# Layer 4 of a four-layer graph network: the adjacency is turned by transposing transfers instead of TensorE and ScalarE

## The chip, the cores and the metric

One core of one Trainium2 chip runs the whole kernel. The metric is the device time of one execution in microseconds. Engines are named TensorE (PE in the profile; PEld is its weight load), VectorE (DVE), ScalarE (ACT), GpSimd (POOL) and SyncE (SP, which here only issues transfers).

## What is computed

Sixteen graphs of 512 nodes with 256 features pass through four layers that share one integer adjacency `adj` (0 or 1, symmetric, with ones on the diagonal). Layers 1 to 3 are attention layers. The change is in layer 4, a gated update of the nodes from their neighbours' mean:

```python
labels = jnp.arange(1, D + 1, dtype=adj.dtype)            # four labels
mask = (adj[None] == labels[:, None, None, None]).astype(dt)
weight = mask / (jnp.sum(mask, axis=-1, keepdims=True) + EPS)
agg = jnp.einsum('dbmn,bnh->bmdh', weight, hid).reshape(..., D * H)
out = jax.nn.relu(_linear(agg, Wd, bd))
r = jax.nn.sigmoid(_linear(out, Wri, bri) + _linear(hid, Wrh, brh))
z = jax.nn.sigmoid(_linear(out, Wzi, bzi) + _linear(hid, Wzh, bzh))
n = jnp.tanh(_linear(out, Wni, bni) + r * _linear(hid, Wnh, bnh))
out = (1.0 - z) * n + z * hid      # then a layer norm over the features
```

## The kernel before

Layer 4 is `gated_phase` (from L1616 on); it starts about 2193 us into the span and runs to the end. Work on a graph is cut into named steps, and for each engine `ORDERS_3` writes out the order of one round by hand. An entry `label.10+4` is step label, number 10, of the graph that is 4 rounds behind the round's own number; `work` walks through the rounds and leaves out graphs that don't exist. So the engines work on up to three graphs in one round, each strictly in its list's order. Buffers come in two sets, one for graphs of even number and one for odd (`STREAMS` is 2). Semaphores count the steps done for each graph, and a step begins with the waits for what it reads and overwrites.

The steps that matter here, for graph g:

- `loadadj` (SP, L1676): loads adj[g] as int32, 1 MB, when the cast of graph g-2 is done. `loadhid` (SP, L1679) loads the node features. `store` (SP, L1685) writes graph g's result out and waits for `finished`, which the last normalising step `norm` counts up. SP's order in a round is store of the oldest graph, then loadadj, then loadhid.
- `cast` (VectorE, L1843): int32 to bf16, 128x2048, into `adj_b`.
- `adjt.0`, `adjt.1` (TensorE, L1716): eight transposes each of 128x128 bf16 blocks into PSUM. They stand in the round behind `label.11` of the older graph and ahead of its `label.12`.
- `adjc.0`, `adjc.1` (ScalarE, L1798): copies of 128x1024 from PSUM into `adj_t`, the turned adjacency.
- `mask.0` to `mask.3` (VectorE, L1851): compares the whole of `adj_t` with one label, 128x2048, and writes the mask as weights for TensorE. `mask.0` waits for `adj_ready`, the count of adjc.
- `map` (TensorE, L1725): features by `Wd`; `maphi`, `maplo` split its result in two halves of precision (ScalarE L1808, VectorE L1863).
- `label.0` to `label.15` (TensorE, L1741): the mask by the mapped features, four row blocks for each of four labels. `count` (VectorE, L1868) takes a label's row sums and their reciprocals, and `mean` (VectorE, L1873) scales and adds each block to `acc`. Label.12 waits for mean.8.
- `turn`, `agghi`, `agglo`: the sum is turned and split (L1760, L1812, L1883). `gate.0` to `gate.7` (TensorE, L1765) wait for both parts and multiply by the gates' weights.

Ahead of mask.0 in VectorE's list stand count.3 and mean.12 to mean.15 of the graph before; behind it come agglo.0, maplo.0, agglo.1 and the rest:

```python
"dve": """
    count.3+4 mean.12+4 mean.13+4 mean.14+4 mean.15+4 mask.0+3 agglo.0+4 maplo.0+3 agglo.1+4 maplo.1+3
...
"sp": """
    store.0+4 loadadj.0+1 loadhid.0+1
```

The helper `product` (L462) issues three matmuls for each product, at L465, L466 and L467; most products of layer 4 show under these lines.

Of the kernel before, what the change touches and what calls it, by code (L numbers as in the profile page):

```python
# [31 lines left out]
NT = N // P  # L32
CT = D // P
# [3 lines left out]
LABELS = 4  # L37
STREAMS = 2
# [32 lines left out]
def by_graph(orders):  # L71
# [330 lines left out]

ORDERS_3 = {
    "pe": """
        label.10+4 label.11+4 adjt.0+3 adjt.1+3 label.12+4 label.13+4 label.14+4 label.15+4 map.0+3 map.1+3
        turn.0+4 turn.1+4 map.2+3 map.3+3 gate.0+4 gate.1+4 label.0+3 label.1+3 gate.2+4 gate.3+4 label.2+3
        label.3+3 gate.4+4 label.4+3 label.5+3 label.6+3 label.7+3 gate.5+4 gate.6+4 gate.7+4 map.4+3 map.5+3
        map.6+3 map.7+3 turnn.0+4 turnn.1+4 label.8+3 label.9+3
    """,
    "act": """  # L410
        adjc.0+3 adjc.1+3 maphi.0+3 maphi.1+3 agghi.0+4 agghi.1+4 maphi.2+3 sigmoid.0+4 maphi.3+3 tanh.0+4
        sigmoid.1+4 sigmoid.2+4 sigmoid.3+4 maphi.4+3 fhi.0+2 tanh.1+4 maphi.5+3 maphi.6+3 fhi.1+2 maphi.7+3
    """,
    "dve": """
        count.3+4 mean.12+4 mean.13+4 mean.14+4 mean.15+4 mask.0+3 agglo.0+4 maplo.0+3 agglo.1+4 maplo.1+3
        maplo.2+3 maplo.3+3 mask.1+3 count.0+3 mean.0+3 reset.0+4 mean.1+3 mean.2+3 candin.0+4 mask.2+3 mean.3+3
        change.0+4 count.1+3 mean.4+3 mean.5+3 mean.6+3 mask.3+3 mean.7+3 new.0+4 reset.1+4 candin.1+4 maplo.4+3
        flo.0+2 change.1+4 maplo.5+3 new.1+4 maplo.6+3 maplo.7+3 flo.1+2 stats.0+4 cast.0+2 count.2+3 mean.8+3
        mean.9+3 mean.10+3 mean.11+3 norm.0+4
    """,  # L420
    "pool": """
        keep.0+4 keep.1+4 hold.0+2 rstd.0+4
    """,
    "sp": """
        store.0+4 loadadj.0+1 loadhid.0+1
    """,
}

# [1187 lines left out]
def gated_phase(nc, name, shared, late, hid_t, adj, out, w, graphs, orders):  # L1616


    with ExitStack() as ctx:
        ph = Phase(nc, ctx, name)  # L1620
        split, ident, ident_b, power = late.split, shared.ident, late.ident_b, shared.power
        bd, ln_g, ln_b, gate_bias = late.bd, late.ln_g, late.ln_b, late.gate_bias
        adj_sb, hid_in = late.adj, late.hid_in
        adj_t = shared.edges
        adj_b = ph.bufs("adj_b", [P, NT, N], BF16)
        hid = [shared.gelu[:, CT * s:CT * (s + 1)] for s in range(STREAMS)]
        feats = [f[:].rearrange("p j d -> p (j d)").rearrange("p (a c n) -> p a c n", a=2, n=N) for f in shared.w2]
        mask = ph.bufs("mask", [P, 2, NT, N], F32R)
# [15 lines left out]
        def steps(k, per):  # L1644
            return Steps(ph.sems(k), per, 0, graphs)

        adj_loaded, hid_loaded = late.adj_loaded, late.hid_loaded
        adj_cast, adj_turned, adj_ready = steps("adj_cast", 1), steps("adj_turned", 2), steps("adj_ready", 2)
        feats_hi, feats_lo, held = steps("feats_hi", CT), steps("feats_lo", CT), steps("held", 1)
        map_done, map_hi, map_lo = (steps(k, 2 * NT) for k in ("map_done", "map_hi", "map_lo"))  # L1650
        masked, counted = steps("masked", LABELS), steps("counted", 2 * LABELS)
# [3 lines left out]
        reset_done, cand_in, cand_ready, kept = (steps(k, CT) for k in ("reset_done", "cand_in", "cand_ready", "kept"))  # L1655
# [12 lines left out]
        with nc.Block(no_gpsimd_drain=True) as block:  # L1668
            @block.sync
            def _(sp):  # L1670
                for k, i, g in work("sp"):
                    s = g % STREAMS
                    if g < STREAMS and k in ("loadadj", "loadhid"):

                        continue
                    if k == "loadadj":  # L1676
                        adj_cast.wait(sp, g - STREAMS, 1)
                        sp.dma_start(adj_sb[s][:], rows(adj[g])).then_inc(adj_loaded.of(g), 16)
                    elif k == "loadhid":  # L1679
# [33 lines left out]
            def _(pe):  # L1713
                for k, i, g in work("pe"):
                    s = g % STREAMS
                    if k == "adjt":  # L1716
                        adj_cast.wait(pe, g, 1)
                        cand_in.wait(pe, g - STREAMS, CT)
                        for t in (2 * i, 2 * i + 1):
                            for q in range(NT):  # L1720
                                at = t % 2 * N + q * P
                                mm = pe.transpose(bank[s][:, 2 + i].bitcast(BF16)[:, at:at + P],
                                                  adj_b[s][:, q, t * P:(t + 1) * P], ident_b[:])
                        mm.then_inc(adj_turned.of(g), 1)
                    elif k == "map":  # L1725
# [15 lines left out]
                    elif k == "label":  # L1741
# [23 lines left out]
                    elif k == "gate":  # L1765
                        b, n = divmod(i, 4)
# [28 lines left out]
            def _(act):  # L1795
                for k, i, g in work("act"):
                    s = g % STREAMS
                    if k == "adjc":  # L1798
                        adj_turned.wait(act, g, i + 1)
                        masked.wait(act, g - STREAMS, LABELS)  # L1800
                        act.activation(adj_t[s][:, 2 * i:2 * i + 2],
                                       bank[s][:, 2 + i].bitcast(BF16).rearrange("p (t n) -> p t n", t=2),
                                       ACT.Copy).then_inc(adj_ready.of(g), 1)
                    elif k == "fhi":
# [27 lines left out]
            def _(dve):  # L1832
# [7 lines left out]
                for k, i, g in work("dve"):  # L1840
                    s = g % STREAMS
                    rows_of = [bank[s][:, t // 2, t % 2 * D:(t % 2 + 1) * D] for t in range(NT)]
                    if k == "cast":  # L1843
                        adj_loaded.wait(dve, g, 16)
                        adj_turned.wait(dve, g - STREAMS, 2)
                        dve.tensor_copy(adj_b[s][:], adj_sb[s][:]).then_inc(adj_cast.of(g), 1)
                    elif k == "flo":
                        feats_hi.wait(dve, g, i + 1)
                        dve.tensor_tensor(feats[s][:, 1, i], hid_in[s][:, i], feats[s][:, 0, i].bitcast(F32),  # L1849
                                          ALU.subtract).then_inc(feats_lo.of(g), 1)  # L1850
                    elif k == "mask":  # L1851
# [131 lines left out]
```

## Time and profile before

| | |
|---|---|
| median of 3 runs | 2985.71 us (2983.81 to 2987.85) |
| profiled execution | 2990.03 us |
| its span | 2988.2 us |
| TensorE, VectorE, ScalarE busy | 97%, 78%, 63% of the span |
| mean granted clock of TensorE | 0.99 of full speed |

The profile's page tells the busy time of each engine, and the trace behind it can be asked for each instruction's start. A timeline gives start and length in microseconds, engine, line, operation, output and inputs, and in brackets the idle time of the engine before the instruction and who ended it. The granted clock is the share of full speed that TensorE was given: 1.00 is 2.4 GHz and 0.50 is 1.2 GHz. Matmuls overlap, so their lengths add up to more than the time they take.

### The profile page before, as it was taken

How to read it: one execution, taken by the hardware profiler on the slowest of the kernel's cores; microseconds unless marked ns; L12 is line 12 of the kernel's file. 1: busy time of each engine (PE TensorE's matmuls, PEld its weight loads, DVE VectorE, ACT ScalarE, POOL GpSimd, SP SyncE). 2: the span in 40 equal slices, each digit the busy share in tenths (PEclk: the TensorE clock that was granted, in tenths of full speed). 3: DMA queues.
4: the chain of work that ended last, by engine and by line, in shares of the span. 5: the costliest groups of instructions: out<-in, count | busy, mean ns of one | idle time of the engine just before them, and what ended most of it. 6: DMA issues, size and time to landing. Idle time of an engine off the chain costs nothing. (4 is left out here: it accounts for less than half of the span.)

```text
span 2988.2 us, 69338 instructions
## 1 busy us (share of the span) xinstructions
PE 2893.9 (97%) x25360; PEld 2511.5 (84%) x25360; DVE 2317.2 (78%) x5450; ACT 1872.2 (63%) x3980; POOL 407.3 (14%) x408
## 2 busy tenths in 40 slices
PE   8999999999999999999999998999979999999997
PEld 6788888888888888888888886999968888888886
DVE  7788888888888877998999897777756766767664
ACT  6677777777777778999999996454532222222221
POOL 1111111112111111000000001111101111101011
PEclk9999999999999999999999999999999999999999
DMA  6344443333444433555555552132310101011110
GB/s 180 79 115 107 108 113 93 93 93 93 101 110 117 122 84 99 132 136 135 142 133 131 152 130 80 51 99 84 109 47 29 57 29 57 29 57 44 42 36 15
DMA packets 194412, 273.64 MB, mean 92 GB/s; under 512 B 22945, under 2 KB 103457, under 8 KB 194081
## 3 DMA queue, kind: packets, MB, share of 16 engines
q1 hardware_dynamic: 194080, 269.20, 34.0%
q8 instruction: 211, 3.46, 0.5%
q14 instruction: 121, 0.98, 0.1%
HBM read 92.95 MB, written 41.94 MB: 45 GB/s over the span
## 5 line engine op out<-in xcount | busy, mean ns | idle before, releaser
L1171 DVE CUSTOM_DVE_ANT_0 l_prob<-l_score_bank,l_bias 128x512 f32<-128x512 f32 x1024 | 686.3, 684 | 93.4 <-PE l_turn_bank L891 39.8
L1006 ACT ACTIVATE l_prob<-l_prob,l_low 128x512 f32<-128x512 f32 x1024 | 730.7, 718 | 42.5 <-DVE l_low L1171 39.5
L891 PE MATMUL l_turn_bank<-shared_ident,l_prob 128*128 128x128 f32 x4096 | 605.0, 275 | 4.6 <-ACT l_prob L1006 2.4
L891 PEld LDWEIGHTS l_turn_bank<-shared_ident,l_prob 128*128 128x128 f32 x4096 | 479.5, 140 | 101.5 <-issue 31.7
L884 PE MATMUL l_score_bank<-l_stack 128*128 128x512 f32 x1024 | 425.4, 450 | 15.5 <-DMA l_stack<-l_parts 13.8
L1012 ACT ACTIVATE l_probT<-l_turn_bank 128x512 f32<-128x512 f32 x640 | 376.8, 592 | 85.7 <-PE l_turn_bank L891 82.3
L1179 DVE COPY l_probT<-l_turn_bank 128x512 f32<-128x512 f32 x384 | 262.3, 683 | 47.5 <-PE l_turn_bank L891 47.0
L907 PE MATMUL l_mix_bank<-l_probT,l_value 128*32 128x128 f32 x8192 | 276.8, 276 | 0.0
L907 PEld LDWEIGHTS l_mix_bank<-l_probT,l_value 128*32 128x32 f32 x8192 | 208.8, 110 | 51.4 <-issue 46.6
L1755 PE MATMUL l_bank<-l_mapped_hi,l_mask 128*128 128x258 f32 x1024 | 239.6, 284 | 11.3 <-DVE l_acc L1880 4.9
L884 PEld LDWEIGHTS l_score_bank<-l_stack 128*128 128x128 f32 x1024 | 181.1, 190 | 46.9 <-issue 18.1
L1006 ACT ACTIVATION_READ_ACCUMULATOR l_prob<-l_prob,l_low 128x1 f32 x1024 | 198.0, 193 | 0.0
L1755 PEld LDWEIGHTS l_bank<-l_mapped_hi,l_mask 128*128 128x128 f32 x1024 | 180.6, 188 | 19.7 <-issue 17.7
L1810 ACT ACTIVATE l_mapped_hi<-l_bank 128x512 fp32r<-128x512 f32 x128 | 76.5, 598 | 177.9 <-PE l_bank L467 177.9
L465 PE MATMUL l_dense<-shared_w2h,l_hidden 128*128 128x256 f32 x512 | 146.0, 285 | 0.0
L467 PE MATMUL l_dense<-shared_w2l,l_hidden 128*128 128x256 f32 x512 | 144.6, 283 | 0.0
L466 PE MATMUL l_dense<-shared_w2h,l_hidden 128*128 128x256 f32 x512 | 144.6, 282 | 0.0
L1072 ACT ACTIVATE shared_gelu<-l_dense,l_b 128x512 f32<-128x512 f32 x128 | 86.6, 688 | 80.6 <-PE l_dense L467 79.6
L1829 ACT ACTIVATE l_acc<-l_acc 128x512 f32<-128x512 f32 x32 | 20.1, 628 | 177.3 <-DVE l_acc L1896 177.3
L851 POOL CAST l_hidden<-shared_gelu 128x512 fp32r<-128x512 f32 x128 | 84.0, 682 | 315.6 <-PE l_dense L467 243.7
L1703 POOL TENSOR_TENSOR l_gate_r<-shared_gelu,l_gate_z 128x512 f32<-128x512 f32 x32 | 41.4, 1295 | 602.0 <-ACT l_gate_z L1825 485.1
L1226 DVE TENSOR_TENSOR l_hidden<-shared_gelu,l_hidden 128x512 fp32r<-128x512 f32 x128 | 103.9, 846 | 24.8 <-POOL l_hidden L851 24.8
(355 smaller groups left out, 7319.8 us busy)
## 6 DMA issues: line engine op xcount, KB each, us to landing
l_stack<-l_parts SPq DMA_DIRECT2D x1024, 128.0 KB, 2.4
l_x_sb<-x SPq DMA_DIRECT2D x32, 512.0 KB, 4.6
shared_adj<-adj SPq DMA_DIRECT2D x16, 1024.0 KB, 7.4
x<-l_xres SPq DMA_DIRECT2D x32, 512.0 KB, 3.2
late_adj<-adj SPq DMA_DIRECT2D x16, 1024.0 KB, 6.5
no_edge<-l_edge SPq DMA_DIRECT2D x16, 512.0 KB, 7.3
l_bias<-no_edge SPq DMA_DIRECT2D x16, 512.0 KB, 4.9
shared_adj<-no_edge SPq DMA_DIRECT2D x16, 512.0 KB, 4.6
```

The source lines that it names most:

```text
L465: pe.matmul(out, lh, rh, start=first, stop=False)
L466: pe.matmul(out, ll, rh, start=False, stop=False)
L467: return pe.matmul(out, lh, rl, start=False, stop=last)
L884: pe.matmul(score_bank[:, n % SCORES], stack[a][:, 0, h, q * P:(q + 1) * P], stack[a][:, 1, h], start=True, stop=True).then_inc(scores, 1)
L891: mm = pe.transpose(turn_bank[:, n % 2, b * P:(b + 1) * P], prob[:, n % 4, b * P:(b + 1) * P], ident[:])
L907: mm = pe.matmul(mix_bank[HD * h:HD * (h + 1), 0, q * P:(q + 1) * P], value[s][:, b, HD * (GH * a + h):HD * (GH * a + h + 1)], probT[:, qu ...
L1006: act.activation(prob[:, n % 4], prob[:, n % 4], ACT.Exp, bias=low[s][:, column(i):column(i) + 1], scale=-1.0, accum_out=total[s][:, colum ...
L1012: act.activation(probT[:, n // GH % 2, n % GH], turn_bank[:, n % 2], ACT.Copy)\
L1171: dve.tensor_tensor_reduce(prob[:, n % 4], score_bank[:, n % SCORES], edges(g)[:, q], -HEAD_SCALE, 3e38, ALU.add, ALU.min, low[s][:, colum ...
L1179: dve.tensor_copy(probT[:, n // GH % 2, n % GH], turn_bank[:, n % 2]).then_inc(copied_dve, 1)
L1226: dve.tensor_tensor(hidden[:, 1, i % 4], gelu[:, i % 4], hidden[:, 0, i % 4].bitcast(F32), ALU.subtract).then_inc(hid_lo.of(g), 1)
L1755: mm = pe.matmul(bank[s][:, m, 0:D + 2], near, mapped_hi[s][:, b, d % 2], start=b == 0, stop=b == NT - 1)
```

## The change

The steps `adjt` of TensorE and `adjc` of ScalarE are gone. SP has a step `adjt` of its own between store and loadadj: it waits for the cast of its graph and for the masks of graph g-2, and issues sixteen transposing transfers from `adj_b` to `adj_t`, one for each 128x128 block of bf16 (32 KB). `adj_ready` counts 16 for each transfer, and mask.0 waits for all 256. The cast waits for the transfers of graph g-2 where it waited for TensorE's transposes. In the order lists the cast moves from the end of VectorE's round to behind mask.1, still with +2, and SP's adjt has +2 where TensorE's had +3.

```diff
     "pe": """
-        label.10+4 label.11+4 adjt.0+3 adjt.1+3 label.12+4 label.13+4 label.14+4 label.15+4 map.0+3 map.1+3
+        label.10+4 label.11+4 label.12+4 label.13+4 label.14+4 label.15+4 map.0+3 map.1+3 turn.0+4 turn.1+4
...
     "act": """
-        adjc.0+3 adjc.1+3 maphi.0+3 maphi.1+3 agghi.0+4 agghi.1+4 maphi.2+3 sigmoid.0+4 maphi.3+3 tanh.0+4
+        maphi.0+3 maphi.1+3 agghi.0+4 agghi.1+4 maphi.2+3 sigmoid.0+4 maphi.3+3 tanh.0+4 sigmoid.1+4 sigmoid.2+4
...
     "dve": """
         count.3+4 mean.12+4 mean.13+4 mean.14+4 mean.15+4 mask.0+3 agglo.0+4 maplo.0+3 agglo.1+4 maplo.1+3
-        maplo.2+3 maplo.3+3 mask.1+3 count.0+3 mean.0+3 reset.0+4 mean.1+3 mean.2+3 candin.0+4 mask.2+3 mean.3+3
+        maplo.2+3 maplo.3+3 mask.1+3 cast.0+2 count.0+3 mean.0+3 reset.0+4 mean.1+3 mean.2+3 candin.0+4 mask.2+3
...
-        flo.0+2 change.1+4 maplo.5+3 new.1+4 maplo.6+3 maplo.7+3 flo.1+2 stats.0+4 cast.0+2 count.2+3 mean.8+3
+        maplo.4+3 flo.0+2 change.1+4 maplo.5+3 new.1+4 maplo.6+3 maplo.7+3 flo.1+2 stats.0+4 count.2+3 mean.8+3
...
     "sp": """
-        store.0+4 loadadj.0+1 loadhid.0+1
+        store.0+4 adjt.0+2 loadadj.0+1 loadhid.0+1
...
-        adj_cast, adj_turned, adj_ready = steps("adj_cast", 1), steps("adj_turned", 2), steps("adj_ready", 2)
+        adj_cast, adj_ready = steps("adj_cast", 1), steps("adj_ready", 16 * NT * NT)
...
+                    elif k == "adjt":
+                        adj_cast.wait(sp, g, 1)
+                        masked.wait(sp, g - STREAMS, LABELS)
+                        for t in range(NT):
+                            for q in range(NT):
+                                sp.dma_start(adj_t[s][:, t, q * P:(q + 1) * P], adj_b[s][:, q, t * P:(t + 1) * P],
+                                             transpose=True).then_inc(adj_ready.of(g), 16)
...
-                        elif t < 2:
+                        else:
                             finished.wait(pe, g - STREAMS, NT)
-                        else:
-                            adj_ready.wait(pe, g, t - 1)
...
-                        adj_turned.wait(dve, g - STREAMS, 2)
+                        adj_ready.wait(dve, g - STREAMS, 16 * NT * NT)
                         dve.tensor_copy(adj_b[s][:], adj_sb[s][:]).then_inc(adj_cast.of(g), 1)
...
-                        adj_ready.wait(dve, g, 2)
+                        adj_ready.wait(dve, g, 16 * NT * NT)
```

## Rows read from the trace of the kernel before

**Rows 1.** The page, busy time (share of the span) and number of instructions

```profile
PE 2893.9 (97%) x25360; PEld 2511.5 (84%) x25360; DVE 2317.2 (78%) x5450; ACT 1872.2 (63%) x3980; POOL 407.3 (14%) x408
```

**Rows 2.** Timeline of SP's issues in layer 4: start, length, line, transfer

```profile
2282.80 0.38 SPq L1687 DMA_DIRECT2D out<-l_acc  x1
...
2568.70 0.38 SPq L1687 DMA_DIRECT2D out<-l_acc  x1
2569.12 0.51 SPq L1678 DMA_DIRECT2D late_adj<-adj  x1
...
2902.44 82.01 SPq L1687 DMA_DIRECT2D out<-l_acc  x3
```

**Rows 3.** Timeline of TensorE, around label.12 and at gate.0

```profile
2563.14 0.28 PE L1755 MATMUL l_bank<-l_mapped_hi,l_mask 128*128 128x258 f32 x1
2563.26 1.07 PE L1722 MATMUL l_bank<-late_ident_b,l_adj_b 128*128 128x128 bf16 x16
2564.50 0.36 PE L1755 MATMUL l_bank<-l_mapped_hi,l_mask 128*128 128x258 f32 x1 [0.17 <-DVE l_acc L1880]
...
2575.37 0.40 PE L465 MATMUL l_bank<-shared_w1l,late_wrih 128*128 128x512 f32 x1
```

**Rows 4.** Timeline of VectorE in the same round

```profile
2563.46 0.16 DVE L1870 TENSOR_SCALAR l_count<-l_bank 128x4 f32<-128x4 f32 x1 [0.92 <-PE l_bank L1755]
...
2563.86 1.66 DVE L1880 SCALAR_TENSOR_TENSOR l_acc<-l_bank,l_count,l_acc 128x256 f32<-128x256 f32 x4
...
2570.57 1.22 DVE L1861 TENSOR_SCALAR l_mask<-shared_adj 128x2048 fp32r<-128x2048 bf16 x1
2573.02 0.69 DVE L1885 SCALAR_TENSOR_TENSOR shared_w1l<-l_bank,shared_w1l 128x512 fp32r<-128x512 f32 x1 [1.24 <-ACT shared_w1l L1814]
...
2574.23 0.68 DVE L1885 SCALAR_TENSOR_TENSOR shared_w1l<-l_bank,shared_w1l 128x512 fp32r<-128x512 f32 x1
...
2580.19 1.22 DVE L1861 TENSOR_SCALAR l_mask<-shared_adj 128x2048 fp32r<-128x2048 bf16 x1
2587.76 0.16 DVE L1870 TENSOR_SCALAR l_count<-l_bank 128x4 f32<-128x4 f32 x1 [6.35 <-PE l_bank L1755]
```

**Rows 5.** Timeline of ScalarE in the same round

```profile
2563.92 1.94 ACT L1801 ACTIVATE shared_adj<-l_bank 128x1024 bf16<-128x1024 bf16 x2 [5.46 <-PE l_bank L1722]
```

**Rows 6.** SP's issues in other stages, and two groups with median time to landing

```profile
8.84 1.07 SPq L744 DMA_DIRECT2D l_bo<-L_gnn_bo  x1
...
1020.19 10.92 SPq L789 DMA_DIRECT2D l_stack<-l_parts  x15
...
l_stack<-l_parts SPq DMA_DIRECT2D x1024, 128.0 KB, 2.4
...
late_adj<-adj SPq DMA_DIRECT2D x16, 1024.0 KB, 6.5
```

**Rows 7.** Windows of 1 us: busy times, then granted clock, DMA share, GB/s

```profile
2203.00:2204.00 1.00, 1.00 (x5) 0.82 (x4) 0.53 (x1) 0.43 (x1) 0.00 (x0) 0.83 0.99 385
...
2954.00:2955.00 1.00, 0.15 (x1) 0.18 (x2) 0.70 (x2) 0.00 (x0) 0.00 (x0) 0.64 0.00 0
...
2957.00:2958.00 1.00, 1.00 (x4) 0.76 (x4) 0.00 (x0) 0.00 (x0) 0.00 (x0) 0.66 0.00 0
```

**Rows 8.** Timeline at the start of layer 4, TensorE and VectorE

```profile
2198.24 1.89 PE L1722 MATMUL l_bank<-late_ident_b,l_adj_b 128*128 128x128 bf16 x16 [6.95 <-DVE l_adj_b L1846]
2208.81 0.36 PE L1755 MATMUL l_bank<-l_mapped_hi,l_mask 128*128 128x258 f32 x1 [1.50 <-DVE shared_w1h L1865]
...
2196.97 1.21 DVE L1846 CAST l_adj_b<-late_adj 128x2048 bf16<-128x2048 int32 x1
2201.29 1.23 DVE L1861 TENSOR_SCALAR l_mask<-shared_adj 128x2048 fp32r<-128x2048 bf16 x1 [3.10 <-ACT shared_adj L1801]
...
2237.51 1.22 DVE L1861 TENSOR_SCALAR l_mask<-shared_adj 128x2048 fp32r<-128x2048 bf16 x1
```

**Rows 9.** The page, DMA queue of the hardware: packets, MB, share of 16 engines

```profile
q1 hardware_dynamic: 194080, 269.20, 34.0%
```

More of the change, by code:

```diff
@@ L404 @@
     "pe": """
-        label.10+4 label.11+4 adjt.0+3 adjt.1+3 label.12+4 label.13+4 label.14+4 label.15+4 map.0+3 map.1+3
-        turn.0+4 turn.1+4 map.2+3 map.3+3 gate.0+4 gate.1+4 label.0+3 label.1+3 gate.2+4 gate.3+4 label.2+3
-        label.3+3 gate.4+4 label.4+3 label.5+3 label.6+3 label.7+3 gate.5+4 gate.6+4 gate.7+4 map.4+3 map.5+3
-        map.6+3 map.7+3 turnn.0+4 turnn.1+4 label.8+3 label.9+3
+        label.10+4 label.11+4 label.12+4 label.13+4 label.14+4 label.15+4 map.0+3 map.1+3 turn.0+4 turn.1+4
+        map.2+3 map.3+3 gate.0+4 gate.1+4 label.0+3 label.1+3 gate.2+4 gate.3+4 label.2+3 label.3+3 gate.4+4
+        label.4+3 label.5+3 label.6+3 label.7+3 gate.5+4 gate.6+4 gate.7+4 map.4+3 map.5+3 map.6+3 map.7+3
+        turnn.0+4 turnn.1+4 label.8+3 label.9+3
     """,
     "act": """
-        adjc.0+3 adjc.1+3 maphi.0+3 maphi.1+3 agghi.0+4 agghi.1+4 maphi.2+3 sigmoid.0+4 maphi.3+3 tanh.0+4
-        sigmoid.1+4 sigmoid.2+4 sigmoid.3+4 maphi.4+3 fhi.0+2 tanh.1+4 maphi.5+3 maphi.6+3 fhi.1+2 maphi.7+3
+        maphi.0+3 maphi.1+3 agghi.0+4 agghi.1+4 maphi.2+3 sigmoid.0+4 maphi.3+3 tanh.0+4 sigmoid.1+4 sigmoid.2+4
+        sigmoid.3+4 maphi.4+3 fhi.0+2 tanh.1+4 maphi.5+3 maphi.6+3 fhi.1+2 maphi.7+3
     """,
@@ L415 @@
         count.3+4 mean.12+4 mean.13+4 mean.14+4 mean.15+4 mask.0+3 agglo.0+4 maplo.0+3 agglo.1+4 maplo.1+3
-        maplo.2+3 maplo.3+3 mask.1+3 count.0+3 mean.0+3 reset.0+4 mean.1+3 mean.2+3 candin.0+4 mask.2+3 mean.3+3
-        change.0+4 count.1+3 mean.4+3 mean.5+3 mean.6+3 mask.3+3 mean.7+3 new.0+4 reset.1+4 candin.1+4 maplo.4+3
-        flo.0+2 change.1+4 maplo.5+3 new.1+4 maplo.6+3 maplo.7+3 flo.1+2 stats.0+4 cast.0+2 count.2+3 mean.8+3
+        maplo.2+3 maplo.3+3 mask.1+3 cast.0+2 count.0+3 mean.0+3 reset.0+4 mean.1+3 mean.2+3 candin.0+4 mask.2+3
+        mean.3+3 change.0+4 count.1+3 mean.4+3 mean.5+3 mean.6+3 mask.3+3 mean.7+3 new.0+4 reset.1+4 candin.1+4
+        maplo.4+3 flo.0+2 change.1+4 maplo.5+3 new.1+4 maplo.6+3 maplo.7+3 flo.1+2 stats.0+4 count.2+3 mean.8+3
         mean.9+3 mean.10+3 mean.11+3 norm.0+4
@@ L1715, in _ @@
                     s = g % STREAMS
[L1716 to L1725, printed above, removed]
+                    if k == "map":
                         half, t = divmod(i, NT)
@@ L1797, in _ @@
                     s = g % STREAMS
[L1798 to L1804, printed above, removed]
+                    if k == "fhi":
                         hid_loaded.wait(act, g, 16)
```

## The prediction

> **What bounds the kernel now.** I read the page's busy times first: TensorE is busy for 97% of the span [rows 1], so in steady state only what stands on TensorE's path, or keeps TensorE waiting, counts. Then the SP timeline of layer 4 [rows 2]. The stores of graphs 0 to 13 start at 2282.80 and, thirteen rounds later, at 2902.44, so a round takes (2902.44 - 2282.80) / 13 = 47.66 us; SP's three issues of a round stand together right behind the store, which waits for `finished`, the last VectorE work of the older graph. Then one round on TensorE, VectorE and ScalarE [rows 3 to 5], for two questions: what the removed work costs there, and how long the mask of the next graph can be late.
>
> **What is removed.** TensorE's sixteen transposes of a graph (`adjt`) take 1.07 us from 2563.26 on. They stand between label.11, whose last matmul starts at 2563.14, and label.12, which starts at 2564.50 after 0.17 us of waiting for `acc`, that is for mean.8 [rows 3]. Mean.8 can't come earlier: VectorE starts the count at 2563.46 as soon as label.11 is done, and after the reciprocal the mean at 2563.86 [rows 4]. This chain starts from label.11 and doesn't pass through the transposes. So without them TensorE idles for about 1.2 us in place of 0.17 us, and label.12 starts at the same time: **gain 0** per graph. If VectorE's chain were shorter, up to 1.07 us a graph could show. ScalarE's two copies (1.94 us) come after 5.46 us of idling [rows 5]: gain 0, and they are not on the way to anything but the mask.
>
> **What is moved on VectorE.** The cast (1.21 us [rows 8]) leaves its place ahead of count.2 and goes behind mask.1. There VectorE idles for 6.35 us before the next count, at 2587.76 [rows 4], and that cover stays. Cost 0; without the cover it would be 1.2 us a graph, some 17 us in all.
>
> **What is added.** Sixteen transposing transfers of 32 KB per graph on SP's queue, between the store and the load of the next adjacency. Those of graph g+2 stand behind the store of graph g in SP's order, so they can't be issued before `finished` of graph g: in the round shown, at 2569.12, where the adjacency load stands now [rows 2]. But VectorE wants mask.0 of that same graph g+2 at 2570.57 [rows 4], only 1.5 us later. Before, TensorE had turned this adjacency a few microseconds ahead and ScalarE had copied it by 2565.9 [rows 5]. Mask.0 now waits for all sixteen. Queued behind it on VectorE stand agglo.0, maplo.0 and agglo.1; TensorE's gate.0 waits for agglo.1.
>
> The slack: gate.0 starts at 2575.37 [rows 3]. Mask.0 takes 1.22 us; agglo.0 starts at 2573.02, agglo.1 at 2574.23 and takes 0.68 us, together 1.89 us for the three [rows 4]. Thus mask.0 may start at 2575.37 - 1.2 - 1.9 = 2572.3 before gate.0 is late; everything past that stalls TensorE one for one, since map.2 and map.3, the only work ahead of gate.0, are done by 2575.37. The next round's store comes that much later as well, so nothing of the delay is made up.
>
> The trace has no transposing transfer, so its price is bounded. From below: SP's shortest issue, 0.38 us each [rows 2], and 2.4 us from issue to landing, the median of the 128 KB copies from SBUF to SBUF [rows 6]; that makes 15 x 0.38 + 2.4 = 8.1 us. From above: the sixteen one after another, each landing before the next moves, 16 x 2.4 = 38.4 us. The nearest rows are these same SBUF copies, which SP issues at 10.92 / 15 = 0.73 us each, and the bias broadcast to 128 partitions, whose issue takes 1.07 us [rows 6]. A block turned across 128 partitions has no cheaper description than either, so I take **1.0 us each**: 15 x 1.0 + 2.4 = 17.4 us.
>
> By it the last transfer of the round shown lands at 2569.12 + 17.4 = 2586.5, and gate.0 is late by 2586.5 - 2572.3 = **14.2 us**. A stall of that length also costs clock. At the start of the layer TensorE had idled for 6.95 us [rows 8] and works at the lower of its two levels, 0.50 or 1.2 GHz, from 2198.24 until a third into 2203:2204, where the granted clock's mean is 0.83: some 5.1 us. Near the end it falls in 2954:2955 and comes back in 2957:2958 after about 2.8 us of work [rows 7]. The same sixteen transposes take 1.89 us at half clock and 1.07 us at full [rows 3, 8], so 43% of such a stretch is lost: 1.2 to 2.2 us, taken as 1.7 us. This happens for graphs 2 to 15, 14 times: 14 x (14.2 + 1.7) = **223 us**.
>
> Graph 0 stands apart. The cast goes first on VectorE now and ends near 2197.0, a cast's length ahead; its transfers land by 2197.0 + 17.4 = 2214.4 where mask.0 ran at 2201.29 [rows 8]. Behind it come the mask and four subtractions, 1.2 + 4 x 0.62 = 3.7 us, so label.0 starts at 2218.1 in place of 2208.81 [rows 8]: 9.3 us, and 1.7 us for the clock: **11 us**. Graph 1's transfers aren't behind a store and are issued with its early cast; from label.0 of graph 0 at 2208.81 to mask.0 of graph 1 at 2237.51 there are 28.7 us [rows 8], which hides them: 0.
>
> The loads behind the transfers: the adjacency load is issued 16 us later, at 2585.1, and lands after 6.5 us [rows 6] at 2591.6. Its cast now stands behind mask.1, which came 9.6 us behind mask.0 [rows 4] and so comes at 2596: 4 to 5 us to spare. Cost 0. It would cost what exceeds that.
>
> The sum is 223 + 11 = 234 us. The profiled execution took 2990.0 us for its span of 2988.2, so 3224; the median of the runs is 4.3 us lower: **3220 us**.
>
> The Trainium skill speaks against this change in two places. Its page "VectorE: DVE Perf Modes", section The three transpose paths, prices a 128x128 bf16 block at 390 ns on TensorE and 1309 ns through the DMA crossbar, and its rules send such a block to TensorE where PSUM will do as destination. An estimate from that page alone would be 16 x 1.31 = 21 us for a graph, and the sum 3275 us or so. Here the trace disagrees with the first figure: in a row TensorE needs 1.07 / 16 = 0.067 us for one [rows 3]. "DMA: Bandwidth & Descriptors", Rules for kernel authors, adds that transfers under 64 KB pay mostly overhead; no transposing one is in this trace.
>
> **The rivals.** A difference of 0.2% (6 us) is about what a measurement of this kernel can tell from none.
>
> *The forecast's mechanism with 0.73 to 1.5 us a transfer.* At 0.73 the transfers take 13.4 us: 14 x (10.2 + 1.7) + 7 = 174 us, 3160. At 1.5 they take 24.9 us: 14 x (21.7 + 1.7) + 19 = 347 us, 3333. Chance 0.66.
>
> *Cheap issues, 0.38 to 0.73 us.* At 0.38, 8.1 us: 14 x (4.9 + 1.2) = 85 us and nothing at graph 0, 3071. For it: a plain load of 1 MB is issued in 0.51 us [rows 2]. Against it: the fifteen SBUF-to-SBUF copies in a row take 0.73 us each [rows 6]. Chance 0.12.
>
> *The transfers run one by one, 1.5 to 2.4 us each.* At 2.4, 38.4 us: 14 x (35.2 + 2.2) + 33 = 557 us, 3542. For it: turning may need a unit that the 16 engines share; nothing in the profile shows it. Chance 0.15.
>
> *It isn't a block transfer.* If each two-byte element went as a packet of its own: the hardware queue's packets took 34.0% x 2988.2 x 16 / 194080 = 0.084 us each [rows 9], a graph has 16 x 16384 elements over 16 engines, so 1370 us a graph, and 14 of them give some 22000 us. Against it: the edit asks for a transposing transfer of whole blocks. Chance 0.02.
>
> *Faster, or no change.* All sixteen land within 2572.3 - 2569.12 = 3.2 us of the first issue, which needs under 0.1 us each. Mask.0 is then not late, and what is left is the start of the layer, where TensorE's first map no longer waits for 1.89 us of transposes, and at most 1.07 us a graph where the label wait shrinks: 2968 to 2984 us. The shortest issue shown takes 0.38 us [rows 2]. Chance 0.03 faster, 0.02 same.
>
> **How the numbers follow.** 3220 is the likeliest case at its middle. The range 3090 to 3430 takes in all of that case, most of the cheap one and the one-by-one case up to some 1.9 us a transfer; outside stand 0.05 for no delay, 0.02 for packets, some 0.02 of the cheap case and 0.07 of the one-by-one case. Slower 0.95, same 0.02, faster 0.03.
>
> **What would show it.** Right: in each round mask.0 is released by a transposing transfer, after some 15 us of idle VectorE; TensorE idles some 14 us before gate.0 and starts it at half clock; the store-to-store distance is near 63.6 us; label.12 starts no earlier behind label.11; graph 1 has no such wait; the 16 issues follow at about 1 us. Wrong: mask.0 isn't waiting; the issues run at under 0.1 or over 2 us; the time lies in another layer; or the adjacency load, now late, is what releases the cast.

## The result, and the profile after

The changed kernel takes 3293.06 us, the median of 4 runs (3289.95 to 3301.56), against 2984.76 us for the kernel before on the same chip. The ratio is 1.1037 with a 95% interval of 1.1024 to 1.1051: slower by 308 us, where 234 were forecast. The profiled execution took 3301.6 us for a span of 3299.5 us, 311.3 more than before's span of 2988.2.

The page, busy time and number of instructions of each engine:

```profile
PE 2916.1 (88%) x25104; PEld 2523.8 (76%) x25104; DVE 2317.0 (70%) x5450; ACT 1843.6 (56%) x3948; POOL 396.3 (12%) x408
```

TensorE has 256 instructions fewer than in [rows 1] (16 for each graph) and is busy for 88% of the span in place of 97%. The page's chain of waits names what took the rest, and its list of costly groups says who waits:

```profile
PE 16%; SPq 9%; DVE 6%; DMA 1%; issue 1%; ACT 0%; POOL 0%; DVEq 0%; POOLq 0%
...
L1851 DVE TENSOR_SCALAR l_mask<-shared_adj 128x2048 fp32r<-128x2048 bf16 x64 | 78.1, 1220 | 308.6 <-DMA shared_adj<-l_adj_b 308.6
```

SP's own issuing (SPq) holds 9% of the span on the path, some 297 us, and the transfers' flight only 1%. VectorE idles for 308.6 us ahead of the 64 masks, all of it behind transposing transfers. The transfers themselves, by line:

```profile
L1684 SPq DMA_TRANSPOSE shared_adj<-l_adj_b x256: 1093/1232/2231, 2194.0 to 3211.1; - x128
...
  DVE l_mask L1851: 308.6, 15
DMA to landing us min/median/max: 2.2/2.4/3.8
```

An issue takes 1.232 us in the median and lands 2.4 us after it; 15 masks wait, those of graph 0 and of graphs 2 to 15. The timeline of SP shows where they stand:

```profile
2193.97 48.13 SPq L1684 DMA_TRANSPOSE shared_adj<-l_adj_b  x32
...
2295.63 0.38 SPq L1694 DMA_DIRECT2D out<-l_acc  x1
...
2641.16 0.38 SPq L1694 DMA_DIRECT2D out<-l_acc  x1
2641.64 20.57 SPq L1684 DMA_TRANSPOSE shared_adj<-l_adj_b  x16
2662.25 0.58 SPq L1678 DMA_DIRECT2D late_adj<-adj  x1
...
3190.72 0.38 SPq L1694 DMA_DIRECT2D out<-l_acc  x1
```

From the store of graph 0 to that of graph 13 a round takes (3190.72 - 2295.63) / 13 = 68.85 us, 21.2 more than the 47.66 of [rows 2]. Sixteen issues in a row last 20.57 us, so they follow each other at (20.57 - 1.23) / 15 = 1.29 us. The same round on VectorE and TensorE:

```profile
2635.92 0.16 DVE L1860 TENSOR_SCALAR l_count<-l_bank 128x4 f32<-128x4 f32 x1 [1.99 <-PE l_bank L1751]
...
2663.33 1.23 DVE L1851 TENSOR_SCALAR l_mask<-shared_adj 128x2048 fp32r<-128x2048 bf16 x1 [20.21 <-DMA shared_adj<-l_adj_b]
...
2665.67 0.68 DVE L1875 SCALAR_TENSOR_TENSOR shared_w1h<-l_bank,shared_w1h 128x512 fp32r<-128x512 f32 x1
...
2674.88 1.22 DVE L1836 CAST l_adj_b<-late_adj 128x2048 bf16<-128x2048 int32 x1
2681.31 0.16 DVE L1860 TENSOR_SCALAR l_count<-l_bank 128x4 f32<-128x4 f32 x1 [5.21 <-PE l_bank L1751]
```

```profile
2635.60 0.28 PE L1751 MATMUL l_bank<-l_mapped_hi,l_mask 128*128 128x258 f32 x1
2636.96 0.35 PE L1751 MATMUL l_bank<-l_mapped_hi,l_mask 128*128 128x258 f32 x1 [1.08 <-DVE l_acc L1870]
...
2647.59 0.39 PE L467 MATMUL l_bank<-late_wdl,shared_w2l 128*128 128x512 f32 x1
2666.49 0.77 PE L465 MATMUL l_bank<-shared_w1h,late_wrih 128*128 128x512 f32 x1 [18.52 <-DVE shared_w1h L1875]
...
2671.73 0.39 PE L465 MATMUL l_bank<-shared_w1h,late_wzih 128*128 128x512 f32 x1
```

Read together: VectorE idles 20.21 us ahead of mask.0, the last transfer being issued at about 2661.0 (2641.64 + 15 x 1.29) and landing 2.4 us later, at 2663.4. Agglo.1 follows, and gate.0 starts after TensorE has been 18.52 us without work. Its first twelve matmuls, 2666.49 to 2671.73, take 5.24 us; at the pitch of 0.233 us that follows they would take 2.8, so 2.4 us are lost. That makes 20.9 of the 21.2 us.

This round has a short stall and a long slow stretch, so it isn't typical in how the two share the loss. Before, the same two stretches met at gate.0, 6.67 us behind the store (2575.37 - 2568.70) and 40.98 us ahead of the next one:

```profile
2616.35 0.38 SPq L1687 DMA_DIRECT2D out<-l_acc  x1
```

Averaged over the thirteen rounds, the stretch from a store to gate.0 grows from 6.65 to 25.71 us, so by 19.1, and the one from gate.0 to the next store from 41.01 to 43.14 us, so by 2.1. The first is the stall, the second what the clock takes. Sixteen transfers last 20.6 to 20.7 us in eight rounds of the fourteen and 21.0 to 21.7 us in the other six.

Label.12 starts 1.36 us behind label.11's last matmul, exactly as in [rows 3] (2564.50 - 2563.14): only what fills the 1.36 us has gone. The windows show the clock (busy times, then granted clock, DMA share, GB/s):

```profile
2650.00:2651.00 1.00, 0.00 (x0) 0.00 (x0) 0.00 (x0) 0.00 (x0) 0.00 (x0) 1.00 0.16 33
2651.00:2652.00 1.00, 0.00 (x0) 0.00 (x0) 0.00 (x0) 0.00 (x0) 0.00 (x0) 0.60 0.02 0
2670.00:2671.00 1.00, 1.00 (x4) 0.76 (x3) 0.00 (x0) 0.00 (x0) 0.00 (x0) 0.50 0.00 0
2671.00:2672.00 1.00, 1.00 (x5) 0.79 (x4) 0.00 (x0) 0.07 (x1) 0.00 (x0) 0.66 0.00 0
```

Idle TensorE falls from 2.4 to 1.2 GHz in 2651:2652 and is back in 2671:2672. While only the transposing transfers run, from 2644 to 2663, the DMA engines are busy for at most 0.16 and move at most 33 GB/s.

At the start, mask.0 of graph 0 waits 20.34 us and TensorE's first label row behind it 15.71, while graph 1's mask, at 2250.34, doesn't wait:

```profile
2215.49 1.23 DVE L1851 TENSOR_SCALAR l_mask<-shared_adj 128x2048 fp32r<-128x2048 bf16 x1 [20.34 <-DMA shared_adj<-l_adj_b]
2250.34 1.22 DVE L1851 TENSOR_SCALAR l_mask<-shared_adj 128x2048 fp32r<-128x2048 bf16 x1
```

The store of graph 0 comes 12.8 us later than in [rows 2], in a layer that began 3.0 us earlier in this execution: VectorE's addition into `late_bri`, ahead of the layer's steps, starts at 2190.70 against 2193.74. That makes 15.9 us. Fourteen times 21.2 us, 15.9 at the start, less those 3.0, are 309.7 of the 311.3 us.

### The profile page after: what moved, and what is told of

Read it like the earlier page. It is cut to its first block and busy times, and to the rows that moved or that the text cites. A ratio compares the mean times of both kernels' runs of the same rounds, so it can differ in the third digit from the quotient of the medians.

```text
span 3299.5 us, 69008 instructions
## 1 busy us (share of the span) xinstructions
PE 2916.1 (88%) x25104; PEld 2523.8 (76%) x25104; DVE 2317.0 (70%) x5450; ACT 1843.6 (56%) x3948; POOL 396.3 (12%) x408
## 2 busy tenths in 40 slices
DMA packets 235369, 282.02 MB, mean 85 GB/s; under 512 B 63904, under 2 KB 144416, under 8 KB 235040
## 3 DMA queue, kind: packets, MB, share of 16 engines
q1 hardware_dynamic: 235040, 277.62, 31.4%
## 5 line engine op out<-in xcount | busy, mean ns | idle before, releaser
L1851 DVE TENSOR_SCALAR l_mask<-shared_adj 128x2048 fp32r<-128x2048 bf16 x64 | 78.1, 1220 | 308.6 <-DMA shared_adj<-l_adj_b 308.6
L1751 PE MATMUL l_bank<-l_mapped_hi,l_mask 128*128 128x258 f32 x1024 | 241.5, 285 | 39.2 <-DVE shared_w1h L1855 18.6
L1815 ACT ACTIVATE l_gate_r<-l_bank,late_bri 128x512 f32<-128x512 f32 x32 | 21.9, 685 | 355.3 <-PE l_bank L467 355.3
L465 PE MATMUL l_bank<-shared_w1l,late_wrih 128*128 128x512 f32 x32 | 17.4, 545 | 134.8 <-DVE shared_w1l L1875 134.8
L465 PE MATMUL l_bank<-shared_w1h,late_wrih 128*128 128x512 f32 x32 | 16.8, 526 | 131.3 <-DVE shared_w1h L1875 131.3
```

The source lines that it names most:

```text
L465: pe.matmul(out, lh, rh, start=first, stop=False)
```

## The experiments

Ratios are to the kernel before, timed on the same chip. It took 2992.43 us beside the first four, 2991.54 beside the next four and 2988.09 beside the last three.

### The same transfers ahead of the store

```diff
     "sp": """
-        store.0+4 adjt.0+2 loadadj.0+1 loadhid.0+1
+        adjt.0+2 store.0+4 loadadj.0+1 loadhid.0+1
```

> SP's order is adjt, store, loadadj, loadhid: the sixteen transposing transfers of a graph go ahead of the store of the older one; nothing else differs from the changed kernel. Theory (the delay is the place behind the store): the transfers start when the early cast is done, some 12 us behind mask.0, take 22 us of a 47.7 us round and land before the next mask.0 wants them. The wait of mask.0 is gone for graphs 1 to 15, a round is 47.7 us again, label.12 still comes 1.3 us behind label.11's end; only graph 0 keeps its 13 us: 2985 + 13 = 2998 us (2993 to 3004). Rival A (the transfers themselves slow the other engines or the loads, wherever they stand): a good part of the 308 us stays, over 3040 us. Rival B (the TensorE time taken away shows once the wait is gone, 1.07 us a graph): 2998 - 17 = 2981 us.

3008.69 us, ratio 1.0054 (1.0040 to 1.0067). SP's timeline in it:

```profile
2554.18 21.54 SPq L1684 DMA_TRANSPOSE shared_adj<-l_adj_b  x16
2588.01 0.38 SPq L1694 DMA_DIRECT2D out<-l_acc  x1
```

and who waited for the transfers, by line:

```profile
  DVE l_mask L1851: 20.3, 1
```

The same sixteen transfers, no cheaper (21.54 us), are over 12 us ahead of the store, and the only mask that waits is graph 0's. The stores follow at 47.65 us, as before the change. So the place behind the store costs nearly all of the 308 us; the transfers' price alone costs nothing in steady state. What is left is 16 us over the kernel before, where 13 were expected, and VectorE's only wait for transfers stands at the start.

### The removed work alone

The kernel before without the transposes and their copies; the masks are taken from `adj_b`, and the cast waits for the masks of graph g-2 in place of its transposes.

```diff
-        label.10+4 label.11+4 adjt.0+3 adjt.1+3 label.12+4 label.13+4 label.14+4 label.15+4 map.0+3 map.1+3
+        label.10+4 label.11+4 label.12+4 label.13+4 label.14+4 label.15+4 map.0+3 map.1+3
...
-        adjc.0+3 adjc.1+3 maphi.0+3 maphi.1+3 agghi.0+4 agghi.1+4 maphi.2+3 sigmoid.0+4 maphi.3+3 tanh.0+4
+        maphi.0+3 maphi.1+3 agghi.0+4 agghi.1+4 maphi.2+3 sigmoid.0+4 maphi.3+3 tanh.0+4
...
-                        dve.tensor_scalar(mask[s][:, i % 2], adj_t[s], float(i + 1), None, ALU.is_equal)\
+                        dve.tensor_scalar(mask[s][:, i % 2], adj_b[s][:], float(i + 1), None, ALU.is_equal)\
```

> The kernel before with the turning left out: no transposes on TensorE, no copies on ScalarE, no transfers; the masks are made from the cast adjacency itself (which is symmetric), the cast stays at the end of VectorE's round. It gives the worth of the removed work alone. Theory (the sixteen transposes stand in a gap that mean.8 sets): gain only at the start of the layer, 1.7 us, so 2983 us (2980 to 2985), the gap ahead of label.12 grows to about 1.1 us. Rival (TensorE is the bound at 97% busy, so what leaves it shows in full): 16 x 1.07 = 17 us, 2968 us.

2990.62 us, ratio 0.9994 (0.9985 to 1.0003). The label matmuls' row, first of the kernel before, for the whole layer:

```profile
L1755 PE MATMUL l_bank<-l_mapped_hi,l_mask 128*128 128x258 f32 x1024 | 239.6, 284 | 11.3 <-DVE l_acc L1880 4.9 <-DVE shared_w1h L1865 4.4 <-DVE shared_w1l L1865 2.0
```

and of this one:

```profile
L1753 PE MATMUL l_bank<-l_mapped_hi,l_mask 128*128 128x258 f32 x1024 | 239.6, 284 | 25.0 <-DVE l_acc L1878 18.6 <-DVE shared_w1h L1863 4.4 <-DVE shared_w1l L1863 2.0
```

The wait for `acc` grows from 4.9 to 18.6 us, so by 13.7; the sixteen graphs' transposes took some 16 x 1.07 = 17 us. Work became waiting, and the time stayed the same within 0.1%.

### Eight transfers in place of sixteen

```diff
-                            for q in range(NT):
+                            for q in range(2):
```

with the counts of `adj_ready` halved. Half of the turned adjacency is never written.

> The changed kernel with eight transposing transfers per graph in place of sixteen; the other half of the turned adjacency is left unwritten, and the masks are made from what is there. Theory (mask.0 waits for SP's issues one after another, 1.29 us each): the wait falls by 8 x 1.29 = 10.3 us at graphs 2 to 15 and at graph 0, 15 x 10.3 = 155 us, 3293 - 155 = 3138 us (3125 to 3150); the half-clock stretch behind the wait stays. Rival (the cost of a transfer is its landing or a common start, not its issue): the wait falls by less than 5 us, over 3215 us.

3147.75 us, ratio 1.0520 (1.0506 to 1.0535). SP's timeline:

```profile
2586.25 10.35 SPq L1684 DMA_TRANSPOSE shared_adj<-l_adj_b  x8
2596.65 0.58 SPq L1678 DMA_DIRECT2D late_adj<-adj  x1
```

The changed kernel would take 1.1037 x 2992.4 = 3302.7 us here, so 155 us went with 8 x 15 = 120 transfers that were waited for: 155 / 120 = 1.29 us each, the spacing seen on SP. The masks' waits fell from 308.6 to 154.1 us. The stall is the number of transfers by SP's price for each, plus a constant that is small beside it.

### Plain copies in their place

```diff
-                                sp.dma_start(adj_t[s][:, t, q * P:(q + 1) * P], adj_b[s][:, q, t * P:(t + 1) * P],
-                                             transpose=True).then_inc(adj_ready.of(g), 16)
+                                sp.dma_start(adj_t[s][:, t, q * P:(q + 1) * P], adj_b[s][:, q, t * P:(t + 1) * P]).then_inc(adj_ready.of(g), 16)
```

> The changed kernel with the same sixteen transfers per graph made plain copies of the blocks, without turning inside a block (so the masks are made from blocks that stand in turned places but aren't turned themselves). It gives what the turning adds to a transfer. Theory (a transposing transfer costs more of SP's time than a copy): issues at 0.45 to 0.75 us, the wait 8 to 12.5 us shorter, 15 times: 3105 to 3170 us. Rival (any 32 KB transfer costs SP this much): about 3293 us. Second rival (turning costs in the transfer, not in the issue): issues stay at 1.2 us but landings fall below 2.4 us, some 3280 us.

3155.45 us, ratio 1.0541 (1.0526 to 1.0555). The copies, by line:

```profile
L1684 SPq DMA_DIRECT2D shared_adj<-l_adj_b x256: 464/601/1559, 2204.4 to 3065.6; - x128
...
  DVE l_mask L1850: 158.0, 15
DMA to landing us min/median/max: 1.7/1.9/3.1
```

Sixteen take 10.48 us in SP's timeline, (10.48 - 0.60) / 15 = 0.66 us apart. Blocks of the same size and place cost 0.63 us more of SP's time and 0.5 us more of flight when they are turned. About half of the loss is thus the turning (3302.7 - 3155.5 = 147 us); the other half is what sixteen plain copies in the same place cost as well. Whether fewer, larger transfers would cost less wasn't tried.

### Is the rest of the stall the clock? 72 and 80 matmuls before gate.0

Two kernels issue matmuls whose results are overwritten, in the time in which TensorE would wait; the second is the first with 80 in place of 72.

```diff
                     elif k == "gate":
                         b, n = divmod(i, 4)
+                        if i == 0 and 1 <= g < 15:
+                            for _ in range(72):
+                                pe.matmul(bank[s][:, 3], split["wri"][0][:, 0, 0:P], feats[s][:, 0, 0], start=True, stop=True)
```

> The changed kernel, and in each of the 14 waits TensorE gets 72 matmuls of 128x512 ahead of gate.0 whose result is overwritten unread (16.8 us at full clock in a wait of 18.5 us). Theory (the wait also costs clock: the twelve matmuls of gate.0 behind it ran at half clock, 0.43 us apart in place of 0.23): the granted clock stays at 1.00 through the round, gate.0 takes 2.3 us less, 14 times, so 32 us less than the changed kernel on the same chip, about 1% (20 to 34 us). Rival (the half-clock stretch is hidden by what gate.0's users wait for): within 5 us of the changed kernel. If the 72 don't fit in the wait, the time is longer than the changed kernel's.

With 72: 3300.66 us, ratio 1.1034 (1.1019 to 1.1049), which is no difference from the changed kernel. That one ran again beside it:

> The changed kernel as it is, beside the one with the filled wait on the same chip: 1.104 times the kernel before (1.102 to 1.105).

3300.71 us, ratio 1.1030 (1.1015 to 1.1045). The fill was too short. TensorE in the kernel with 72:

```profile
2653.62 16.96 PE L1765 MATMUL l_bank<-shared_w2h,late_wrih 128*128 128x512 f32 x72
...
2673.11 0.73 PE L465 MATMUL l_bank<-shared_w1h,late_wrih 128*128 128x512 f32 x1 [2.53 <-DVE shared_w1h L1878]
```

After the 72 it idles 2.53 us, and gate.0 starts slowly all the same: the window 2675:2676 has a granted clock of 0.50. So this kernel couldn't tell the clock's share apart.

> As e5_filled_wait with 80 overwritten matmuls in place of 72. There 2.5 us of idling were left ahead of gate.0 and the granted clock still fell in them, so the twelve matmuls of gate.0 began at half clock all the same. Theory: with 0.7 us left the clock stays at 1.00, gate.0's matmuls stand 0.23 us apart from the first on, and the time is 20 to 35 us under the changed kernel, ratio 1.092 to 1.097 against the kernel before. Rival (the clock costs nothing at the end of the round): ratio 1.103 as in e5.

With 80: 3280.88 us, ratio 1.0981 (1.0964 to 1.0998), some 15 us under the changed kernel. Its TensorE:

```profile
2640.61 18.83 PE L1765 MATMUL l_bank<-shared_w2h,late_wrih 128*128 128x512 f32 x80
...
2660.17 0.47 PE L465 MATMUL l_bank<-shared_w1h,late_wrih 128*128 128x512 f32 x1 [0.72 <-DVE shared_w1h L1878]
```

Only 0.72 us are idle and gate.0 runs at full clock, pitch 0.23 us. The clock's loss exists and is gone in this round, but the gain is 15 us and not the 20 to 35 expected. The rounds say why. From gate.0 to the next store they take 42.90 us on average in the repeat of the changed kernel and 41.22 here: 1.7 us a round come back, not 2.4, since 2.4 was read from one of the dearest rounds. And graph 1's wait, behind transfers that took 22.55 us, was longer than its 80 matmuls:

```profile
2322.80 0.47 PE L465 MATMUL l_bank<-shared_w1l,late_wrih 128*128 128x512 f32 x1 [1.94 <-DVE shared_w1l L1878]
...
2324.00:2325.00 1.00, 1.00 (x4) 0.81 (x3) 0.00 (x0) 0.00 (x0) 0.00 (x0) 0.50 0.69 264
```

Against that, the transfers got slower. SP's timeline in the round above:

```profile
2634.46 21.42 SPq L1684 DMA_TRANSPOSE shared_adj<-l_adj_b  x16
```

Over fourteen rounds the sixteen transfers average 21.5 us here and 21.3 in the kernel with 72, against 20.9 in the changed kernel and its repeat. The masks' waits are 316.5 us in sum against 308.4 in the repeat, and the stretch from a store to gate.0 is 0.6 us longer. So thirteen rounds gain 13 x (1.7 - 0.6) = 14 us, near the 15 measured. Why the transfers are slower in the two filled kernels is open.

### Graph 0 as before

The kernel with the transfers ahead of the store, but graph 0 is turned by TensorE and ScalarE; the other fifteen by transfers.

```diff
     "pe": """
-        label.10+4 label.11+4 label.12+4 label.13+4 label.14+4 label.15+4 map.0+3 map.1+3 turn.0+4 turn.1+4
+        adjt.0+2 adjt.1+2 label.10+4 label.11+4 label.12+4 label.13+4 label.14+4 label.15+4 map.0+3 map.1+3 turn.0+4 turn.1+4
...
     "act": """
-        maphi.0+3 maphi.1+3 agghi.0+4 agghi.1+4 maphi.2+3 sigmoid.0+4 maphi.3+3 tanh.0+4 sigmoid.1+4 sigmoid.2+4
+        adjc.0+2 adjc.1+2 maphi.0+3 maphi.1+3 agghi.0+4 agghi.1+4 maphi.2+3 sigmoid.0+4 maphi.3+3 tanh.0+4 sigmoid.1+4 sigmoid.2+4
...
-                    elif k == "adjt":
+                    elif k == "adjt" and g:
```

> As e1_before_store, and graph 0 alone is turned by TensorE and ScalarE as before, while graphs 1 to 15 go by transfers. Theory (what is left over in e1 is the wait of graph 0's mask): that wait and the late label.0 go, and the time is that of the kernel before or 1 us less, ratio 0.9995 (0.999 to 1.0005): the TensorE time taken away stays unused in front of label.12. Rival (the transfers cost something in steady state too): ratio over 1.002. Rival (the removed work pays once nothing waits): ratio 0.995.

2994.45 us, ratio 1.0007 (0.9998 to 1.0016). The median is a little above the range expected, 0.999 to 1.0005, but no difference from the kernel before is shown, and both rivals, over 1.002 and 0.995, are out: the 16 us of the start are gone. TensorE waits 18.5 us for `acc`, as in the kernel without the turning.

### Filling the gap that the transposes leave

The kernel just above, with map.2 moved in between label.11 and label.12, and map.3 behind label.15; the counts that ScalarE's copies and the maps wait for are fitted to this order.

```diff
-        adjt.0+2 adjt.1+2 label.10+4 label.11+4 label.12+4 label.13+4 label.14+4 label.15+4 map.0+3 map.1+3 turn.0+4 turn.1+4
-        map.2+3 map.3+3 gate.0+4 gate.1+4 label.0+3 label.1+3 gate.2+4 gate.3+4 label.2+3 label.3+3 gate.4+4
+        adjt.0+2 adjt.1+2 label.10+4 label.11+4 map.2+3 label.12+4 label.13+4 label.14+4 label.15+4 map.3+3 map.0+3 map.1+3 turn.0+4 turn.1+4
+        gate.0+4 gate.1+4 label.0+3 label.1+3 gate.2+4 gate.3+4 label.2+3 label.3+3 gate.4+4
```

> As e6_first_by_tensore, and the next graph's map.2 stands between label.11 and label.12 where the transposes stood, map.3 between label.15 and map.0; ScalarE's copies wait for the counts that this order gives. Banks 2 and 3 are free there, since no transposes go through them any more. Theory (the gap ahead of label.12 is 1.1 us of TensorE time that independent work can use, the one ahead of map.0 0.3 us): a round is 1.0 to 1.3 us shorter, ratio 0.9945 to 0.996 against the kernel before, and faster than e6 by 0.4% or so. Rival (VectorE's chain from the norm to the next map and mask sets the round, not TensorE): within 0.1% of e6.

3015.86 us, ratio 1.0086 (1.0072 to 1.0099): slower, which neither side expected. TensorE, then VectorE at gate.0:

```profile
2441.30 0.82 PE L1779 MATMUL l_bank<-shared_ident,l_acc 128*128 128x128 f32 x6
2444.43 0.47 PE L465 MATMUL l_bank<-shared_w1h,late_wrih 128*128 128x512 f32 x1 [2.31 <-DVE shared_w1h L1903]
```

```profile
2442.40 0.69 DVE L1903 SCALAR_TENSOR_TENSOR shared_w1h<-l_bank,shared_w1h 128x512 fp32r<-128x512 f32 x1 [2.10 <-ACT shared_w1h L1829]
```

Nothing waits at label.12 any more, but map.2 and map.3 had covered the way from turn over agghi and agglo to gate.0, and now 2.31 us of it lie open. The wait has moved, and grown: a round takes 48.35 us in place of 47.65. Four rounds of the thirteen take 49.9 to 50.1, since the clock falls after the same 2.31 us:

```profile
2492.82 0.47 PE L465 MATMUL l_bank<-shared_w1l,late_wrih 128*128 128x512 f32 x1 [2.31 <-DVE shared_w1l L1903]
...
2495.00:2496.00 1.00, 1.00 (x4) 0.81 (x3) 0.00 (x0) 0.00 (x0) 0.00 (x0) 0.50 0.00 0
```

So the next kernel keeps that cover: map.2 in the gap, turn right behind map.0, and map.1 and map.3 behind turn; ScalarE and VectorE do agghi and agglo earlier too.

```diff
-        adjt.0+2 adjt.1+2 label.10+4 label.11+4 map.2+3 label.12+4 label.13+4 label.14+4 label.15+4 map.3+3 map.0+3 map.1+3 turn.0+4 turn.1+4
+        adjt.0+2 adjt.1+2 label.10+4 label.11+4 map.2+3 label.12+4 label.13+4 label.14+4 label.15+4 map.0+3 turn.0+4 turn.1+4 map.1+3 map.3+3
...
-        adjc.0+2 adjc.1+2 maphi.0+3 maphi.1+3 agghi.0+4 agghi.1+4 maphi.2+3 sigmoid.0+4 maphi.3+3 tanh.0+4 sigmoid.1+4 sigmoid.2+4
+        adjc.0+2 adjc.1+2 maphi.0+3 agghi.0+4 agghi.1+4 maphi.1+3 maphi.2+3 sigmoid.0+4 maphi.3+3 tanh.0+4 sigmoid.1+4 sigmoid.2+4
...
-        count.3+4 mean.12+4 mean.13+4 mean.14+4 mean.15+4 mask.0+3 agglo.0+4 maplo.0+3 agglo.1+4 maplo.1+3
+        count.3+4 mean.12+4 mean.13+4 mean.14+4 mean.15+4 mask.0+3 agglo.0+4 agglo.1+4 maplo.0+3 maplo.1+3
```

> As e7_map_in_gap, but turn.0 and turn.1 come right behind map.0, ahead of map.1 and map.3, and agghi and agglo of ScalarE and VectorE each ahead of the copies of map.1. In e7 TensorE waited 2.3 us a round ahead of gate.0, since map.2 and map.3 no longer stood behind turn to cover agghi and agglo. Theory: map.1 and map.3 (2.8 us) cover them here, the wait ahead of gate.0 is under 0.3 us, and the gap behind label.11 stays filled: a round is 1.0 to 1.3 us shorter than the 47.66 of before, ratio 0.9940 to 0.9965. Rival (the round is set by VectorE and the norm, whatever TensorE does): ratio over 0.999.

2981.14 us, ratio 0.9975 (0.9965 to 0.9984): 7 us faster than the kernel before, if by less than the 0.9940 to 0.9965 expected. TensorE:

```profile
2560.81 0.28 PE L1771 MATMUL l_bank<-l_mapped_hi,l_mask 128*128 128x258 f32 x1
2560.93 0.39 PE L465 MATMUL l_bank<-late_wdh,shared_w2h 128*128 128x512 f32 x1
...
2562.31 0.28 PE L1771 MATMUL l_bank<-l_mapped_hi,l_mask 128*128 128x258 f32 x1
...
2571.95 0.39 PE L467 MATMUL l_bank<-late_wdl,shared_w2h 128*128 128x512 f32 x1
2572.18 0.40 PE L465 MATMUL l_bank<-shared_w1l,late_wrih 128*128 128x512 f32 x1
```

Map.2 fills 1.38 us between the two labels, and gate.0 follows map.3 without a wait. To see whether the gain comes from the gap or from the new place of turn, the latter was put alone into the kernel before:

```diff
-        label.10+4 label.11+4 adjt.0+3 adjt.1+3 label.12+4 label.13+4 label.14+4 label.15+4 map.0+3 map.1+3
-        turn.0+4 turn.1+4 map.2+3 map.3+3 gate.0+4 gate.1+4 label.0+3 label.1+3 gate.2+4 gate.3+4 label.2+3
+        label.10+4 label.11+4 adjt.0+3 adjt.1+3 label.12+4 label.13+4 label.14+4 label.15+4 map.0+3 turn.0+4 turn.1+4
+        map.1+3 map.2+3 map.3+3 gate.0+4 gate.1+4 label.0+3 label.1+3 gate.2+4 gate.3+4 label.2+3
```

with the same two edits of ScalarE's and VectorE's order as above.

> The kernel before with the same move of turn, agghi and agglo, its transposes on TensorE and nothing else changed: map.0, turn.0, turn.1, map.1, map.2, map.3. It tells how much of e9 comes from this move. Theory: nothing, since gate.0 wasn't waiting: ratio 0.999 to 1.001. Rival: the move alone gives what e9 gives.

2997.06 us, ratio 1.0030 (1.0018 to 1.0041): 9 us slower, where no effect was expected. The stores come every 48.15 us there, against 47.66 before and 46.81 with the gap filled. So the new place costs 0.5 us a round, of which TensorE's wait of turn.0 for the last mean shows half (3.3 us in 13 rounds, 0.25 each); the other half isn't located. The rest of the way, 48.15 - 46.81 = 1.34 us a round, is put down to the filled gap: that is the 1.07 us of transposes that the change removes, and a little of the wait beside them. It is a difference of two kernels that also differ in ScalarE's copies and in who turns the adjacency; the kernel with graph 0 as before shows that these alone change nothing.

## Why the prediction held, and where it was off

**What is removed is worth nothing: right.** Label.12 keeps its 1.36 us behind label.11, and the kernel without the turning shows it alone (0.9994). The prediction named only a shorter chain on VectorE as a way to get the time back. The kernel with map.2 in the gap shows another: the wait for mean.8 stays as long, and other work fills it.

**The cast costs nothing, and the loads neither: right.** The cast stands at 2674.88 in front of 5.21 us of idle VectorE, and didn't wait for the load issued at 2662.25. With the order of SP alone changed the rounds are as before.

**The place behind the store decides: right.** Mask.0 is released by a transposing transfer in graphs 2 to 15 and in graph 0, not in graph 1, and TensorE stalls one for one. Moving the same transfers one place ahead ends it.

**The price of a transfer: the term that was mis-sized.** The step was "a block turned across 128 partitions has no cheaper description than either, so I take 1.0 us each". It measured 1.29 us from one to the next (the landing of 2.4 us was right). The plain copy of the same block shows that the nearest rows were a fair price for the transfer without the turning (0.66 us here, 0.73 in [rows 6]); the turning adds 0.63 us, which no row of before could show. The stall was 19.1 us on average where 14.2 were expected: 15 x 0.29 = 4.4 us by the price, the rest by rounds whose transfers took up to 21.7 us. That is 14 x 4.9 = 68 us. The clock's loss was 2.1 us on average in place of 1.7: 6 us. The start cost 15.9 in place of 11, again by those 4.4 us: 5 us. 234 + 68 + 6 + 5 = 313, and in the profiled execution layer 4 lost 14 x 21.2 + 15.9 = 313. Less 3.0, since the layer began earlier there, that is 310 of its 311 us.

The estimate made beside the sum from the Trainium skill's page "VectorE: DVE Perf Modes", section The three transpose paths, used 1309 ns for a block; the trace agrees, with 1.29 us from one issue to the next, and the 3275 us it gave lay nearer than my 3220. Its 390 ns for TensorE isn't what a block costs in a row, 0.067 us [rows 3]; no run here shows one alone. The Trainium skill's page "DMA: Bandwidth & Descriptors", Rules for kernel authors, says that under 64 KB one pays mostly overhead. The trace agrees: the DMA engines are busy for at most 0.16 while SP issues, and halving the number of transfers halves the loss.

**The rivals.** The span from 0.73 to 1.5 us, forecast with 0.66, holds the measured 1.29. Cheap issues, 0.38 to 0.73 us, are out, and so is no delay: fourteen masks wait behind the stores. One by one, 2.4 us each, is out: the spacing is half of the flight, so they overlap. Packets of an element are out: the hardware queue has 235040 packets against 194080 [rows 9], 40960 more, 160 for each transfer. (The prediction's 22000 us for that case is what sixteen graphs would take; its fourteen give 14 x 1370 = 19200.)

## What to carry to other kernels

On a queue that works in order, a transfer's place counts before its price: look at what the instruction ahead of it waits for, and at when its reader wants it. Here the same sixteen transfers cost nothing in a steady round ahead of a store that waits for the oldest graph, and 21 us a round behind it. Work removed from the busiest engine was worth nothing here, since another engine's chain ended at the same point. It paid only once other work was moved into the gap, and only when that work wasn't the cover of another chain.

## What the runs showed of the hardware

A transposing transfer of a 128x128 bf16 block within SBUF holds SP for 1.23 us and comes every 1.29; a plain copy of that block takes 0.60 and 0.66. The pace of the turning is that of SP's issues, with the DMA engines busy for at most 0.16. Even the first issue of the layer, with no transposing transfer ahead of it, takes 1.21 us in the changed kernel:

```profile
2193.97 1.21 SPq L1684 DMA_TRANSPOSE shared_adj<-l_adj_b  x1
```

Sixteen in a row took 20.2 to 22.6 us, with no cause found for the spread: they are longer in most rounds of the kernels whose wait is filled, but 20.24 us occurs beside a working TensorE too, in the kernel with the transfers ahead of the store.

In the round shown of the changed kernel, TensorE, idle from 2648.0 on, kept 2.4 GHz until 2651:2652 and then worked for 5.2 us before it was back at that level. Short waits ahead of gate.0 went both ways. Of the 14 behind the 72 matmuls, 2.16 to 2.85 us long, 13 were followed by the lower level and one, of 2.24 us, wasn't. Of the 14 waits of 2.31 us in the kernel with map.2 in the gap, four were and ten weren't. Behind the 80 matmuls the one of 1.94 us was, and the other thirteen, of 1.16 us and less, weren't. So the length of a single wait didn't decide it.
